# A two-layer graph network on one core: landing by the statistics instruction, a reordered opening, permuted rows

**Trace summary.** One profiled execution on the slowest core, in us unless ns is written; L12 is line 12 of the kernel. 1 busy time (PEld: TensorE's weight loads), 2 busy tenths in 40 slices (PEclk: granted clock), 3 DMA queues, 4 the chain that ended last, 5 costly groups with the idle time before them and its releaser, 6 DMA issues.

```text
span 1894.3 us, 14371 instructions
## 1 busy us (share of the span) xinstructions
PE 1791.2 (95%) x4889; PEld 891.1 (47%) x4889; DVE 1677.5 (89%) x1887; ACT 1645.3 (87%) x1375; POOL 80.4 (4%) x120
## 2 busy tenths in 40 slices
PE   5877989999999999999999999999999999999995
PEld 3432434344444444444444444444444566666663
DVE  6999999999999999999999899989997778887786
ACT  7999999999999999999999999999995555555553
POOL 0000000000000000000000000000000000000000
PEclk9999999999999999999999999999999999999997
DMA  7556768686878786768576766675656999999992
GB/s 304 199 177 239 287 262 298 264 291 235 308 252 308 259 318 217 279 233 297 193 273 217 288 238 246 198 260 200 249 195 245 348 376 365 357 356 376 361 381 85
DMA packets 77737, 513.11 MB, mean 271 GB/s; under 512 B 9312, under 2 KB 10208, under 8 KB 18912
## 3 DMA queue, kind: packets, MB, share of 16 engines
q1 hardware_dynamic: 67104, 481.78, 68.5%
q0 software_dynamic: 10560, 30.42, 5.6%
HBM read 494.34 MB, written 17.83 MB: 270 GB/s over the span
## 4 chain that ended last, share of the span: by engine, by line
PE 37%; ACT 37%; DVE 17%; issue 6%; DMA 3%; SPq 0%; POOL 0%; ACTq 0%; DVEq 0%
PE acc L868 13%; ACT wt L416 12%; ACT wt L422 11%; ACT wt L428 11%; PE acc L960 7%; PE acc L895 6%; DVE wt L598 5%; DVE wt L604 4%; DVE pair_lo L762 3%; PE acc L950 3%; DMA pair<-in_adj 3%; PE acc L952 3%; PE acc L951 3%; PE acc L908 2%; ACT pair_hi L487 2%
## 5 line engine op out<-in xcount | busy, mean ns | idle before, releaser
L868 PE MATMUL acc<-wt,msg 128*128 128x512 f32 x2048 | 927.4, 602 | 62.8 <-DVE wt L604 62.4
L598 DVE SCALAR_TENSOR_TENSOR wt<-pair,wt 128x2048 f32<-128x2048 f32 x256 | 585.9, 2289 | 88.4 <-ACT wt L422 87.8
L868 PEld LDWEIGHTS acc<-wt,msg 128*128 128x128 f32 x2048 | 388.1, 192 | 570.9 <-issue 479.2
L604 DVE SCALAR_TENSOR_TENSOR wt<-pair,wt 128x2048 f32<-128x2048 f32 x256 | 584.5, 2284 | 0.0
L416 ACT ACTIVATE wt<-pair 128x2048 f32<-128x2048 f32 x256 | 485.3, 1896 | 11.8 <-DMA pair<-in_adj 7.6
L428 ACT ACTIVATE wt<-wt 128x2048 f32<-128x2048 f32 x256 | 485.1, 1895 | 1.7 <-DVE wt L598 1.7
L422 ACT ACTIVATE wt<-wt 128x2048 f32<-128x2048 f32 x256 | 484.9, 1894 | 0.0
L762 DVE TENSOR_TENSOR pair_lo<-pair,pair_hi 128x1024 fp32r<-128x1024 f32 x170 | 205.7, 1219 | 74.8 <-ACT pair_hi L487 73.6
L908 PE MATMUL acc<-other,tan 128*128 128x512 f32 x528 | 237.4, 592 | 0.0
L895 PE MATMUL acc<-pair,tan 128*128 128x512 f32 x456 | 205.0, 592 | 0.0
L487 ACT ACTIVATE pair_hi<-pair 128x1024 fp32r<-128x1024 f32 x170 | 170.2, 1047 | 10.9 <-PE acc L952 10.1
(11 more groups left out here) (147 smaller groups left out, 717.2 us busy)
## 6 DMA issues: line engine op xcount, KB each, us to landing
pair<-in_adj SPq DMA_DIRECT2D x389, 1024.0 KB, 5.2
other<-in_adj SPq DMA_DIRECT2D x66, 1024.0 KB, 6.9
early_sums<-part POOLq DMA_DIRECT2D x36, 256.0 KB, 4.2
x_in<-in_x_cols POOLq DMA_DIRECT2D x16, 256.0 KB, 4.1
tan<-in_x_cols SPq DMA_DIRECT2D x4, 1024.0 KB, 11.7
x_rows<-row POOLq DMA_DIRECT2D x16, 256.0 KB, 6.0
x_in<-x_rows POOLq DMA_DIRECT2D x16, 256.0 KB, 6.6
part<-early_sums POOLq DMA_DIRECT2D x16, 256.0 KB, 8.2
```

The source lines that it names most:

```text
L598: v.scalar_tensor_tensor(buf, pair[n % NA][:, :, :], 0.5, buf, ALU.subtract, ALU.mult).then_inc(z_ready, 1)
L604: v.scalar_tensor_tensor(buf, pair[n % NA][:, :, :], 1.0, buf, ALU.is_lt, ALU.mult).then_inc(w_ready, 1)
L868: last = mm(acc0[odd][:, :], msg[:, b, t, :], wt[(i * NB + b) % NX][:, t, :], start=(b == 0 and t == 0), stop=(b == NB - 1 and t == T - 1))
```

**Old kernel.**

- median of 3 runs: 1892.94 us (1892.48 to 1893.04)
- profiled execution / span: 1896.14 / 1894.3 us
- PE, DVE, ACT busy, whole span: 95%, 89%, 87%
- ACT busy of 500.00:1000.00 us: 495.74 us
- 0.00:20.00 us: DMA share, rate: 0.93, 363 GB/s
- 1500.00:1700.00 us: PE, DVE, ACT busy: 197.53, 161.85, 112.28 us
- 1500.00:1700.00 us: DMA share, rate: 0.97, 363 GB/s
- chain of the last landing: DVE L786 at 1879.42 us, last store issued at 1890.14 us

**Reference program.**

```python
def reference(x, adj, W0, B0, W1, b1):        # x (8192,128), adj (8192,8192), float32
    msg = x @ W0 + B0
    w = where(adj < 1.0, exp(-(1/adj - 1)**2 / (2*0.5*0.5)), 0.0)
    x = layernorm(x + w @ msg)
    h = proj(mobius_matvec(W1, x)); h = proj(mobius_add(h, hyp_bias))   # per row, norms and tanh
    t = logmap0(h)                            # the "tangents"
    h = proj(expmap0(adj @ t))
    y = proj(expmap0(relu(logmap0(h))))
    return layernorm(x + y)                   # last axis, 128 wide
```

**Patch.** The landing's mean and variance come from `bn_stats` and `bn_aggr` in place of two reductions, a subtraction and ScalarE's Square; its scalings work on one 128-column group at a time with per-partition scalars. The landing has two VectorE stages and one ScalarE stage fewer. In the opening, block 1 is loaded earlier, the first `x_in` load later, ScalarE does the first `Ln` ahead of the bias arithmetic, and TensorE's fold of the bias is spread over the first row. Rows of a 512-row block are permuted so that a partition's four rows lie together in `x1_dram` and the output (2 KB); `adj` and `x` are permuted on the host to match.

```diff
-LAND_VECTOR = (3, 9, 10, 12, 14, 15, 16, 17, 18, 20, 22, 23)
-LAND_SCALAR = (8, 11, 13, 19, 21)
+LAND_VECTOR = (3, 9, 10, 12, 14, 15, 16, 17, 20, 21)
+LAND_SCALAR = (8, 11, 13, 19)
...
-    x1_blocks = x1_dram.rearrange("(n t p) f -> n p t f", t=T, p=P)
-    out_blocks = out.rearrange("(n t p) f -> n p t f", t=T, p=P)
+    out_blocks = out.rearrange("(n p t) f -> n p t f", p=P, t=T)
...
             for dst, src in ((w0_sb, w0), (b0_sb, b0), (b1_sb, b1)):
                 sp.dma_start(dst, src).then_inc(small_loaded, 16)
+            load(0, 1)
...
-                if i < 3:
-                    load(0, i + 1)
+                if i < 2:
+                    load(0, i + 2)
...
+            pool.wait_ge(l0_done, 1)
             pool.dma_start(x_in[:, :, :], x_blocks[0]).then_inc(xin_loaded, 16)
...
             logs(0)
+            bias_norm()
+            inverses(0)
             logs(1)
-            inverses(0)
...
                 if stage == 3:
-                    act.wait_ge(y_dev_ready, i + 1)
-                    nc.scalar.activation(sq[:, :, :], row[:, :, :], ACT.Square).then_inc(dev_sq_ready, 1)
-                if stage == 4:
                     act.wait_ge(y_var_ready, i + 1)
...
-            halves(0)
+            def opening():
+                bias_square()
+                halves(0)
+                bias_vector()
...
                 if stage == 6:
                     after_mark()
-                    link(v.tensor_tensor(x1_t[:, :, :], x1_t[:, :, :], wide(18), ALU.mult))
...
-                    mark(v.tensor_tensor(row[:, :, :], x1_t[:, :, :], x_in[:, :, :], ALU.add))
+                    for t in range(T):
+                        ins = v.scalar_tensor_tensor(row[:, t, :], x1_t[:, t, :], s[:, 18, t:t + 1], x_in[:, t, :],
+                                                     ALU.mult, ALU.add)
+                    ins.then_inc(y_sum_ready, 1)
                 if stage == 7:
-                    after_mark()
-                    link(v.tensor_reduce(q(3), row[:, :, :], AX, ALU.add))
-                    mark(v.tensor_scalar(q(1), q(3), -1.0 / P, None, ALU.mult))
+                    dve.wait_ge(y_sum_ready, i + 1)
+                    for t in range(T):
+                        ins = v.bn_stats(stats[:, t, :], row[:, t, :])
+                    link(ins)
+                    for t in range(T):
+                        ins = v.bn_aggr(moments[:, t, :], stats[:, t, :])
+                    ins.then_inc(y_var_ready, 1)
                 if stage == 8:
-                    after_mark()
-                    v.tensor_tensor(row[:, :, :], row[:, :, :], wide(1), ALU.add).then_inc(y_dev_ready, 1)
+                    dve.wait_ge(y_rstd_ready, i + 1)
+                    v.tensor_scalar(q(30), moments[:, :, 1].unsqueeze(1), LN_EPS, None, ALU.add)
...
                 if stage == 9:
-                    dve.wait_ge(dev_sq_ready, i + 1)
-                    v.tensor_reduce(q(0), sq[:, :, :], AX, ALU.add).then_inc(y_var_ready, 1)
...
-                if stage == 11:
-                    v.tensor_tensor(row[:, :, :], row[:, :, :], wide(3), ALU.mult).then_inc(y_ready, 1)
+                    after_mark()
+                    for t in range(T):
+                        ins = v.tensor_scalar(row[:, t, :], row[:, t, :], moments[:, t, 0:1], s[:, 3, t:t + 1],
+                                              ALU.subtract, ALU.mult)
+                    ins.then_inc(y_ready, 1)
...
-        "x_cols": x.T,
-        "adj": adj.reshape(NB, BLK, NB, T, P).transpose(0, 2, 4, 3, 1),
+        "x_cols": x.reshape(NB, P, T, P).transpose(3, 0, 2, 1).reshape(P, N),
+        "adj": adj.reshape(NB, P, T, NB, P, T).transpose(0, 3, 4, 5, 2, 1).reshape(NB, NB, P, T, BLK),
```

More of the change, by code:

```diff
@@ L181, in gnn_kernel @@
         s = sb("s", [P, 32, T])
+        stats = sb("stats", [P, T, 6])
+        moments = sb("moments", [P, T, 2])
         with ExitStack() as first:
@@ L260, in gnn_kernel @@
         relu_sq_ready = sem("relu_sq_ready")
-        y_dev_ready = sem("y_dev_ready")
-        dev_sq_ready = sem("dev_sq_ready")
+        y_sum_ready = sem("y_sum_ready")
         y_norms_ready = sem("y_norms_ready")
@@ L362, in store_x1 @@
                 pool.wait_ge(x1_ready, i + 1)
-                pool.dma_start(x1_blocks[i], row[:, :, :]).then_inc(x1_stored, 16)
+                pool.dma_start(x1_dram[i], row[:, :, :]).then_inc(x1_stored, 16)
                 pool.wait_ge(x1_stored, (i + 1) * 16)
@@ L374, in _ @@
                     store_x1(n // NB - 1)
-            pool.dma_start(x_in[:, :, :], x1_blocks[0]).then_inc(y_xin_loaded, 16)
+            pool.dma_start(x_in[:, :, :], x1_dram[0]).then_inc(y_xin_loaded, 16)
             pool.wait_ge(part_stored, len(FLUSHES) * 16)
@@ L387, in _ @@
                 if i + 1 < NB:
-                    pool.wait_ge(y_dev_ready, i + 1)
-                    pool.dma_start(x_in[:, :, :], x1_blocks[i + 1]).then_inc(y_xin_loaded, 16)
+                    pool.wait_ge(y_sum_ready, i + 1)
+                    pool.dma_start(x_in[:, :, :], x1_dram[i + 1]).then_inc(y_xin_loaded, 16)
                 pool.wait_ge(y_ready, i + 1)
@@ L402, in chained @@
                 act.wait_ge(act_step, count)
[L405 to L409, removed]
             def logs(n):
@@ L462, in lift, with bias_norm @@
                     nc.scalar.activation(q(28), q(27), ACT.Ln, bias=1.0).then_inc(sumart_ready, 1)
+            def bias_norm():
+                act.wait_ge(bias_sq, 1)
+                chained(nc.scalar.activation(c[:, 1:2], c[:, 0:1], ACT.Ln), 1)
+                nc.scalar.activation(c[:, 2:3], c[:, 1:2], ACT.Exp, scale=-0.5)
+                chained(nc.scalar.activation(c[:, 3:4], c[:, 1:2], ACT.Exp, scale=0.5), 2)
+                nc.scalar.activation(c[:, 4:5], c[:, 3:4], ACT.Exp, scale=-2.0).then_inc(bias_exp, 1)
             logs(0)
+            bias_norm()
+            inverses(0)
             logs(1)
-            inverses(0)
             for n in range(NB * NB):
@@ L519, in land @@
                 if stage == 3:
-                    act.wait_ge(y_dev_ready, i + 1)
-                    nc.scalar.activation(sq[:, :, :], row[:, :, :], ACT.Square).then_inc(dev_sq_ready, 1)
-                if stage == 4:
                     act.wait_ge(y_var_ready, i + 1)
-                    chained(nc.scalar.activation(q(1), q(0), ACT.Ln, scale=1.0 / P, bias=LN_EPS),
+                    chained(nc.scalar.activation(q(1), moments[:, :, 1].unsqueeze(1), ACT.Ln, bias=LN_EPS),
                             i * 2 + 4 + 2 * NB)
@@ L559, in links, with bias_square @@
                 assert state["count"] == count, state["count"]
-            def pre():
+            def bias_square():
                 dve.wait_ge(small_loaded, 48)
@@ L565, in pre, with bias_vector @@
                 v.tensor_scalar(c[:, 0:1], c[:, 5:6], MIN_NORM2, None, ALU.max).then_inc(bias_sq, 1)
+            def bias_vector():
                 dve.wait_ge(bias_exp, 1)
@@ L579, in pre, with fold @@
                 link(v.tensor_tensor(c[:, 3:4], c[:, 5:6], c[:, 6:7], ALU.mult))
[L580 to L587, removed]
+            def fold(b):
+                if b == 3:
+                    dve.wait_ge(hb_turned, 1)
+                    v.tensor_copy(hb_col[:, :], turned[:, 0, 0:1]).then_inc(hbcol_ready, 1)
+                if b == 5:
+                    dve.wait_ge(wb_done, 1)
+                    v.tensor_copy(w1c_sb[:, P:P + 1], mx_ps[:, 0, 0:1]).then_inc(wb_ready, 1)
+                if b == 7:
+                    dve.wait_ge(fold_done, 1)
+                    v.tensor_copy(w1c_sb[:, :], mx_ps[:, 1, 0:P + 1]).then_inc(fold_ready, 1)
             def messages(b):
@@ L604, in masks @@
                 v.scalar_tensor_tensor(buf, pair[n % NA][:, :, :], 1.0, buf, ALU.is_lt, ALU.mult).then_inc(w_ready, 1)
[L606 to L611, removed]
             def lift(i, k):
@@ L739, in body @@
                         masks(i * NB + b)
-                        if not first:
+                        if first:
+                            fold(b)
+                        else:
                             lift(i - 1, 2 * b + 1)
@@ L744, in step @@
                 links(PRE_LINKS + (i - 1) * LIFT_LINKS, 0 if first else LIFT_LINKS, body)
-            halves(0)
+            def opening():
+                bias_square()
+                halves(0)
+                bias_vector()
+            links(0, PRE_LINKS, opening)
             step(0, 0, first=True)
@@ L819, in land @@
-                    mark(v.tensor_scalar(q(1), q(3), -1.0 / P, None, ALU.mult))
-                if stage == 8:
-                    after_mark()
-                    v.tensor_tensor(row[:, :, :], row[:, :, :], wide(1), ALU.add).then_inc(y_dev_ready, 1)
-                if stage == 9:
-                    dve.wait_ge(dev_sq_ready, i + 1)
-                    v.tensor_reduce(q(0), sq[:, :, :], AX, ALU.add).then_inc(y_var_ready, 1)
-                if stage == 10:
-                    dve.wait_ge(y_rstd_ready, i + 1)
```

(37 more changed lines are left out.)

**After the run.** The kernel now needs 0.6% less time.

The changed kernel takes 1882.43 us (median of 4 runs, 1879.27 to 1882.77), the kernel before 1892.99 us (4 runs, 1892.48 to 1893.71): a ratio of 0.994, 95% interval 0.9923 to 0.9957. The profiled execution took 1882.77 us, with a span of 1881.0 us.

What follows compares the result with a forecast made beforehand. ScalarE was taken to bound the opening and main stage, TensorE's waits for split halves the late stage and tail. 1892.9 - 2.8 - 4 - 3.4 gave about 1882.7 us; predicted 1883.0, range 1877.0 to 1889.5.

Steps and rivals of the forecast that it cites:

- The late term: Late stage: less waiting of TensorE for split halves and shorter VectorE landings take off 4 us of 12.7.
- The bound: Late stage: all that TensorE's weight loads of split blocks lose to VectorE, 12.7 us, as an upper limit.
- the step that cut it to 4: Late stage: DMA at 97% leaves little room, so only 4 us of the 12.7 were taken.
- The opening: Kernel start: third block one megabyte earlier in the queue, first Ln ahead of the bias arithmetic; 2.8 us off.
- The tail: Last two landings: each loses about 0.7 us of VectorE work and a ScalarE handover of about 1 us; 3.4 us.
- The larger pieces: Claimed to hardly count; no time of their own in the sum.
- The rival: Landings: short operations cost 0.35 us each without overlap, 5.6 us against 4.3, giving 1911 us; chance of slower 0.04.
- The estimates for the sets: Each landing on VectorE: 1.1 us per set of four passes, 0.9 statistics, 0.5 merging; 3.6 us against 4.3.

**Why the prediction was right in time and wrong in its terms.**

The forecast was 1883.0 us, by a sum that takes off 2.8 us in the opening, 4 us in the late stage (measured from the first landing to the last but one) and 3.4 us in the tail (from there to the issue of the last store). The kernel took 1882.43 us. That the total fits so closely is luck: two terms were mis-sized and one cost was not seen, and the errors cancel. By the traces it is 0.8 us from the opening, 9.1 from the late stage and 3.5 from the tail, less 2.8 lost after the last store: 10.6 us, and 10.6 us were measured.

**The main cause: the landing.** With the landing by the statistics instruction alone, opening and rows as before, the kernel took 1880.0 us against 1892.76 (ratio 0.9934). The late stage went from 378.6 to 369.5 us and the tail from 26.8 to 23.3, the same as in the full change. The other two parts, the reordered opening and the permuted rows, each run alone, left these stretches at 378.6 and 26.8 us.

**How it does that.** TensorE needs a high half from ScalarE and a low half from VectorE for each split block. Both engines work in program order, and the old landing made them hand over twice: VectorE centred the row, ScalarE stood before its Square (72.4 us in all) and so held up the next high half, VectorE reduced the squares, and ScalarE waited again (16.3 us) for the logarithm. The statistics come from VectorE alone, so one handover is left (44.7 us), and VectorE's affected work falls from 4.3 to 3.5 us a landing. The chain of a row of ten blocks then holds TensorE alone, and the row takes 30.0 us and not 30.8. That is 3.2 us for the four such rows; the other 5.9 us lie in stretches of other lengths, two of which gained 2.0 and 1.7 us.

**What part did how much.** Burdens were put back on the new landing, one after the other. A VectorE pass of 0.69 us a landing returned 3.3 us of the late stage and nothing of the tail. ScalarE's Square with its ordered wait and its old slots returned 2.2 and 2.1 us; the reduction of the squares returned 0.9 and 0 us more while nobody waited for it, and a further 2.8 and 1.9 us when ScalarE's logarithm did. So the tail is one chain, and what counts there is what others wait for: the pass was free off the chain, and cost 1.0 us when it stood ahead of the Square. With the Square and this round trip of its sums the tail is 27.3 us, no shorter than before. The crossing between two engines costs nothing there by itself: with the Square moved to VectorE on the kernel before, one handover fewer and one pass more, the tail was 26.9 us against 26.8, the late stage 379.8 against 378.6, and the time 1894.21 against 1892.76.

The late stage is work and waits together, partly hidden behind TensorE, and they do not add: pass and Square at once returned 4.3 us, not 5.5. With Square and round trip it is 375.4 us; the last 3.2 us up to 378.6 are not assigned. Pass and round trip together were not tried, nor were the old slots without the Square, so the Square's 2.2 and 2.1 us hold a share of the slots that is not known.

**The late term, forecast 4 us, measured 9.1.** The bound was sound: TensorE's weight loads waited 12.7 us for VectorE's low halves, and 4.0 us are left. What failed was the step that cut it to 4 because the DMA engines were 97% busy. At 98% they moved 377 GB/s where they had moved 363, and 375 with the landing alone; among the waits of this stage, before and after, none is for a loaded block. So the share of 97% was no ceiling here. The Trainium skill ("DMA: Bandwidth & Descriptors", Specifications) gives an HBM limit of about 358 GB/s for a core, as half of what a stack gives to two cores. Taken as a ceiling for this kernel, which runs on one core, it would have left nothing to win; the trace, with 363 and 377, goes beyond it.

**The opening, forecast 2.8 us, measured 0.8 by the trace.** ScalarE did start on the third block 2.4 us earlier. The step that failed is that this would be handed on whole: the fifth block still stood behind all four pieces of `x`, and ScalarE waited 1.53 us for it, so 0.8 us was left. With the opening alone the kernel took 1891.53 us against 1892.76, ratio 0.9996 (0.9987 to 1.0006), no difference clear of the scatter.

**The tail, forecast 3.4 us, measured 3.5.** Right in size, and right that both VectorE's work and the Square leave the chain. The split was off: 0.7 us of VectorE work and a handover of 1 us were taken for each of two landings. In the last one, from the scaling of `x_t` to the store's issue, the trace has 6.60 us before and 5.04 after; 0.66 of the 1.56 us is the Square, and 0.90 is VectorE. The other 1.9 us lie ahead of that, where the last two landings meet.

**The larger pieces (2 KB a partition where it was 512 B), forecast to hardly count.** Right for the late stage (378.6 us with and without), but they cost 2.8 us at the end: GpSimd's closing DRAIN lasted 4.14 us where it had lasted 0.96. With the permuted rows alone the kernel took 1894.5 us against 1892.76 (ratio 1.001, 1.0 to 1.0019). The landing alone, without this part and without the opening, was 2.4 us faster than the whole change (1880.0 us); the opening with the landing but without the pieces was not tried.

**The rival, 1911 us by short operations of 0.35 us without overlap, fell.** Four of 347 ns took 1.14 us together. The estimates for the sets (1.1 for four passes, 0.9 for the statistics, 0.5 for their merging) came out as 1.14 and 1.11, 0.87 and 0.38. Sixteen operations took 0.8 us less than the seven before them because they stand for three passes over the row and a merging, in place of six passes. The Trainium skill ("VectorE: DVE Perf Modes", Rules for kernel authors) advises to minimize the count of operations. For one pass the trace agrees: it took 0.69 us as one operation and 1.14 as four.

**What to carry to other kernels.**

When two engines feed a third in program order, ask of any side job between them who waits for it, and not for its work alone: the same reduction cost 0.9 us of the late stage while nobody waited and 3.7 when the other feeder did. Taking a handover away gained nothing here where a pass came in its place. Before a busy share is taken as a ceiling, look in the chain and the waits for somebody who waits for that resource. And follow an earlier load down its queue to the first block that did not move, since that one takes the lead back.

**What was not expected of the hardware.**

The store pieces of 2 KB shortened GpSimd's issue of an output store from 756 to 545 ns, yet its closing DRAIN grew from 0.96 to 4.14 us, the same in both kernels with these pieces, while the last store itself landed in 2.3 us against 2.7. Which transfer the DRAIN waits on, or whether it waits on one, was not tried and stays open.
